# Graph attention and a sorted expert stage on one core: the split of s ahead of the softmax shift, idle products on TensorE, halves turned, a ring of 12 tiles, and the last group's scatters ahead of the first store

**Profile.** How to read it: one execution, slowest core, us unless ns; L and a number is a source line. 1 busy time by engine, 2 the same in 40 slices (tenths; PEclk the granted TensorE clock), 3 DMA queues, 4 the chain that set the end, 5 groups by cost and what they waited for, 6 DMA issues and landing times.

```text
span 378.0 us, 9357 instructions
## 1 busy us (share of the span) xinstructions
PE 313.7 (83%) x2349; PEld 282.1 (75%) x2356; DVE 244.6 (65%) x1056; ACT 247.2 (65%) x796; POOL 178.7 (47%) x203
## 2 busy tenths in 40 slices
PE   7787679888768443299899999999999999999970
PEld 4666467677655342199799989999999999999960
DVE  4756676999976997737655556555665655655540
ACT  3577466676765321278587877778878888778830
POOL 4839100175465377757644434444444444444540
PEclk9989585988985885579999999999999999999995
DMA  7981121319811011322212211222222212122100
GB/s 200 294 241 57 55 74 39 111 54 198 134 51 36 22 53 58 91 56 73 82 57 64 58 44 44 56 57 72 59 65 67 56 44 62 43 55 59 29 0 0
DMA packets 42231, 28.07 MB, mean 74 GB/s; under 512 B 5188, under 2 KB 40030, under 8 KB 42182
## 3 DMA queue, kind: packets, MB, share of 16 engines
q1 hardware_dynamic: 37222, 18.69, 20.4%
q0 software_dynamic: 4960, 8.80, 7.5%
HBM read 16.78 MB, written 12.23 MB: 77 GB/s over the span
## 4 chain that ended last, share of the span: by engine, by line
PE 57%; DVE 20%; DMA 7%; issue 5%; ACT 4%; POOL 3%; SPq 1%; POOLq 0%; ACTq 0%; DVEq 0%
PE at_ps L1371 20%; PE wh_ps L1350 17%; DVE rows L634 4%; DMA out_x<-o_sb,xt 3%; DMA xt<-sorted_rows 3%; DVE lrelu L607 3%; PE at_ps L1369 3%; PE q_ps L1275 3%; PE at_ps L1283 2%; PE q_ps L1340 2%; PE q_ps L1263 2%; PE q_ps L1266 2%; DVE less_max L612 1%; ACT hid L545 1%; PE q_ps L1261 1%
## 5 line engine op out<-in xcount | busy, mean ns | idle before, releaser
L345 POOL DMA_INDIRECT out_x<-o_sb,xt x91 | 89.8, 987 | 107.3 <-DVE o_sb L1170 100.4
L545 ACT ACTIVATE hid<-wh_ps,pair_w 128x128 f32<-128x128 f32 x364 | 103.4, 368 | 16.1 <-PE wh_ps L1350 15.7
L1371 PE MATMUL at_ps<-experts,hid 128*128 x728 | 111.5, 288 | 0.0
L1350 PE MATMUL wh_ps<-xnT,pair_w 128*128 128x128 f32 x728 | 98.9, 280 | 0.1
L1371 PEld LDWEIGHTS at_ps<-experts,hid 128*128 128x128 f32 x728 | 96.0, 192 | 2.6
L338 POOL DMA_INDIRECT sorted_rows<-rows,pos x64 | 61.9, 967 | 70.6 <-DVE pos L835 53.2
L1350 PEld LDWEIGHTS wh_ps<-xnT,pair_w 128*128 128x128 f32 x728 | 90.1, 195 | 0.6 <-issue 0.4
L843 DVE COPY pair_w<-experts 128x258 f32 x182 | 55.2, 303 | 28.5 <-issue 19.4
L1167 DVE SCALAR_TENSOR_TENSOR o_sb<-at_ps,xt 128x128 f32<-128x128 f32 x91 | 31.9, 351 | 54.5 <-PE at_ps L1371 54.2
L554 ACT ACTIVATE xn<-xt 128x128 f32<-128x128 f32 x91 | 44.4, 489 | 21.3 <-DMA xt<-sorted_rows 20.9
L1369 PE MATMUL at_ps<-experts,ones_bf 65*128 x182 | 41.0, 225 | 4.3 <-ACT hid L545 4.0
(11 more groups left out here) (198 smaller groups left out, 382.2 us busy)
## 6 DMA issues: line engine op xcount, KB each, us to landing
xt<-sorted_rows SPq DMA_DIRECT2D x91, 66.5 KB
xin<-in_x SPq DMA_DIRECT2D x8, 512.0 KB, 4.6
adj_sb<-in_adj SPq DMA_DIRECT2D x8, 512.0 KB, 4.5
sorted_rows<-no_row SPq DMA_DIRECT2D x1, 1862.0 KB, 17.7
out_x<-o_sb,xt POOLq DMA_INDIRECT x91
experts<-in_L_ffn_W SPq DMA_DIRECT2D x1, 1024.0 KB, 8.9
experts<-in_L_ffn_W SPq DMA_DIRECT2D x2, 512.0 KB, 8.7
sorted_rows<-rows,pos POOLq DMA_INDIRECT x64
```

The source lines that it names most:

```text
L345: nc.gpsimd.indirect_dma_start(out=out_v, out_offset=bass.IndirectOffsetOnAxis(ap=xt[:, n % XR, TOK:TOK + 1].bitcast(I32), axis=0), in_=o_ ...
L545: last = nc.scalar.activation(hid[:, n % WR, q, :], wh_ps[:, n % WR, q * P:(q + 1) * P], ACT.Gelu, bias=pair_w[:, n % WR, k, B1 + c:B1 + c ...
L1350: last = nc.tensor.matmul(wh_ps[:, n % WR, q * P:(q + 1) * P], pair_w[:, n % WR, k, c * P:(c + 1) * P], xnT[:, n % 2, :], start=True, stop ...
L1371: last = nc.tensor.matmul(at_ps[:, n % 2, cols], hid[:, n % WR, k * HC + c, :], experts[:, bass.ds(e, 1), W2C + c * P:W2C + (c + 1) * P], ...
```

**Starting point.**

| | us |
|---|---|
| median of 3 runs | 376.71 (373.24 to 379.16) |
| the profiled execution | 379.74 |
| its span, first to last instruction | 378.0 |
| mean granted clock of TensorE | 0.895 of 2.4 GHz |
| busy: PE, DVE, ACT, POOL | 313.7, 244.6, 247.2, 178.7 |

**Task.**

```
h  = layernorm(x);  Wh = h @ W;  s1 = Wh @ a1;  s2 = Wh @ a2
e  = leaky_relu(s1[:, :, None] + s2[:, None, :], 0.2)
x  = x + softmax(where(adj > 0, e, -9e15), axis=2) @ Wh

xn = layernorm(x);  probs = softmax(xn @ gate_w + gate_b)
top2_vals, top2_idx = top_k(probs, 2)
for each expert k:            # weight 0 where k is not among the two
    x += weight[k] * (gelu(xn @ W1[k] + b1[k]) @ W2[k] + b2[k])
```

**Change tried.**

- `split_s(i + 2)` stands ahead of `softmax_shift(i + 1)` in DVE's loop.
- The turn of s goes into half 1 of `q_ps`, and PE waits for ACT's copy of it only after the two mask products of half 0.
- For groups 3 and on `turn_x`, `copy_xT` and `project` take half 1 first.
- `keep_busy_later` runs products of ones into bank 0 of `wh_ps`: 6 ahead of `score(7)`, 12 ahead of `attend(7)`, 16 between the early table's turn and `count_ranks(7)`.
- The ring has 12 slots.
- POOL scatters all eight graphs of the last group ahead of the first store.

```
-XR = 8
+XR = 12
...
+        def turn_order(g):
+            return (0, 1) if g < 3 else (1, 0)
...
-            sort_rows(last, last + 2)
+            sort_rows(last, N_GRAPHS)
             for n in range(NT):
                 store_tile(n)
-                if last + 2 + n < N_GRAPHS:
-                    sort_rows(last + 2 + n, last + 3 + n)
...
-                act.wait_ge(xT_done, 2 * g + h + 1)
+                act.wait_ge(xT_done, 2 * g + 1 + turn_order(g).index(h))
...
-                nc.scalar.activation(s_rows[:, :], q_ps[0:32, 0:P], ACT.Copy).then_inc(s_ready, 1)
+                nc.scalar.activation(s_rows[:, :], q_ps[0:32, 512:512 + P], ACT.Copy).then_inc(s_ready, 1)
...
+                    copy_xT(i + 3, 1)
                     copy_xT(i + 3, 0)
-                    copy_xT(i + 3, 1)
...
+                if i + 2 < NG:
+                    split_s(i + 2)
                 if i + 1 < NG:
                     softmax_shift(i + 1)
-                if i + 2 < NG:
-                    split_s(i + 2)
...
+            def keep_busy_later(count):
+                pe.wait_ge(wh_ready, NG)
+                for _ in range(count):
+                    nc.tensor.matmul(wh_ps[:, 0, :], ones_bf[:, 0:P], ones_bf[:, :], start=True, stop=True)
...
-                for h in range(2):
+                for h in turn_order(g):
...
-                for k in range(GB):
-                    if k % 4 == 0:
-                        pe.wait_ge(xT_ready, 2 * g + 1 + k // 4)
+                for h in turn_order(g):
+                    pe.wait_ge(xT_ready, 2 * g + 1 + turn_order(g).index(h))
+                    for k in range(4 * h, 4 * h + 4):
...
-                pe.wait_ge(s_ready, g + 1)
                 pe.wait_ge(mask_ready, g + 1)
...
+                    if h == 0:
+                        pe.wait_ge(s_ready, g + 1)
...
             for i in range(NG):
+                if i + 3 == NG + 1:
+                    keep_busy_later(6)
                 if i + 1 < NG:
                     score(i + 1)
+                if i + 3 == NG + 2:
+                    keep_busy_later(12)
                 attend(i)
...
             turn_table(0)
+            keep_busy_later(16)
             count_ranks(NG - 1)
```

More of the change, by code:

```diff
@@ L1238, in project @@
                     pe.wait_ge(setup_act, 3)
-                for k in range(GB):
-                    if k % 4 == 0:
-                        pe.wait_ge(xT_ready, 2 * g + 1 + k // 4)
-                    dst, o = bank(wh_ps, k)
-                    last = nc.tensor.matmul(dst[:, o * WE:(o + 1) * WE], xT[:, k, :], w_ext[:, :], start=True, stop=True)
+                for h in turn_order(g):
+                    pe.wait_ge(xT_ready, 2 * g + 1 + turn_order(g).index(h))
+                    for k in range(4 * h, 4 * h + 4):
+                        dst, o = bank(wh_ps, k)
+                        last = nc.tensor.matmul(dst[:, o * WE:(o + 1) * WE], xT[:, k, :], w_ext[:, :], start=True, stop=True)
                 last.then_inc(wh_done, 1)
@@ L1254, in score @@
                     pe.wait_ge(rank_ready, g - 3)
-                nc.tensor.transpose(q_ps[0:32, 0:P], s_cols[:, :, :, :].bitcast(F32).rearrange("n h w g -> n (h w g)"),
+                nc.tensor.transpose(q_ps[0:32, 512:512 + P], s_cols[:, :, :, :].bitcast(F32).rearrange("n h w g -> n (h w g)"),
                                     ident[:, :]).then_inc(s_done, 1)
-                pe.wait_ge(s_ready, g + 1)
                 pe.wait_ge(mask_ready, g + 1)
```

**Outcome.** Change in run time: -4.0%.

| | median (range), us | executions |
|---|---|---|
| before | 377.37 (373.24 to 380.64) | 10 |
| after | 361.38 (361.12 to 362.67) | 10 |

The ratio is 0.9597, with a 95% interval of 0.9565 to 0.9629: 4% faster, 16 us by the medians. The ratio leaves out executions that took over 1.5% longer than the fastest of their kernel (two of the ten of before), and so is not the quotient of the medians. The profiled execution took 361.11 us, span 359.4. Forecast were 356.0, in a range of 350.5 to 362.5.

A forecast was written before the change was run, and what follows sets the result against it. Bound by a loop through all engines in the graph stage, and by PE's 2.12 us tiles with DMA waits in the expert stage. Gains 10.3 + 2.7 + 9.2 = 22.2 us off 378.2 gave 356.0 us, range 350.5 to 362.5.

The forecast's parts named there:

- first rival: Graph loop: every score and attend at 1.2 GHz, PE the path again, loop gain only 4.9 us; 361.4 us, chance 0.13.
- The fourth: Expert stage: the ring still runs dry for half of the stalls, 4.6 us missing; 360.6 us, chance 0.08.
- second rival: Idle products leave the clock at 1.2 GHz, or it falls before `chosen`; 2.7 us missing, 358.7 us, chance 0.12.
- Split first: Graph loop: with the split ahead of `leaky` PE starts 2.4 us sooner and `exp` becomes the path; gain 10.3 us.
- Halves and masks: Graph loop: shorter `score`, no longer last, and PE freed 0.8 us earlier under cover of `exp` or DVE; gain 0.
- Idle products: PE around the last groups: the 16 raise the clock for the last ranks, turn and first up products; gain 2.7 us.
- Ring of 12: Expert stage: 12 slots hide store-to-load trips of 7 us; gain 9.2 us, bounds 4.6 and 9.2.
- Scatters: POOL: all scatters of the last group delay the first store to 172.1, without stalling tile 12; cost 0, up to 3.
- The third: DVE in the graph loop: `split_s` waits for ACT's `copy_wh` ahead of `leaky`, about 5 us late; 386 us, chance 0.02.

The follow-up runs named there:

- first profile of before: The kernel before, unchanged, as first profiled: the profiled execution took 379.74 us, against a median of 376.71.
- second profile: The kernel before, unchanged, profiled once more: median 376.76 us, ratio 1.0056; the profiled execution took 377.54 us.
- 30 products: The changed kernel with 30 idle products in place of 16 ahead of the last ranks: 359.73 us, ratio 0.9559.
- the profile that holds the clock: The changed kernel with 40 idle products ahead of count_ranks(6), 30 for 16 ahead of the last ranks, 3 behind, late table's turn one tile later: 358.01 us.

**Why the prediction was right, and which terms were off.**

The side was right, the mechanisms of the loop and of the ring were the forecast ones, and the time was in the range. But 361.4 lies outside the 353 to 359 that the forecast gave itself; the range reached up to it on account of the first and fourth rivals, neither of which happened, and that is luck. The forecast of 356.0 lies 5.1 us below the profiled 361.11 because two terms of the sum were mis-sized, and for one of them, the idle products, the second rival's mechanism is what happened.

**Split first, 10.3.** Right: 9.7 by the first profile of before, 9.9 by the second. The chain was worked out as `exp` 2.3, transposes 5.3 to 5.4 and row sum 9.1 us after the split; in iteration 5 they came 2.28, 5.34 and 8.87 after it. By iteration, 3.3, 3.0, 0.8 and 3.2 were forecast and 2.5, 3.3, 0.5 and 3.3 measured. Iteration 0 missed, as `leaky` there took 4.05 us in place of the 3.6, and the split 0.51 in place of some 0.2. Both ran beside POOL's last operations on the biases b2, from 34.04 to 38.75. In the profiles with 30 products and with none, iteration 0 began some 2 us later for reasons ahead of the loop; the second `leaky` there began at 38.9 to 39.0, behind the end of POOL's last operation (38.4 to 38.5), and took 0.68, and the two together 2.13. So what slows DVE there goes with POOL's work. The changed kernel, then the one with 30 products:

```profile
35.15 2.15 POOL L370 TENSOR_TENSOR b_raw<-b_rest,b_part 65x1024 f32<-65x1024 f32 x1
...
35.24 4.05 DVE L608 SCALAR_TENSOR_TENSOR lrelu<-scores 128x512 f32<-128x512 f32 x2
...
37.37 1.38 POOL L372 COPY experts<-b_raw 1x1024 f32<-1x1024 f32 x1
```

```profile
37.52 2.13 DVE L608 SCALAR_TENSOR_TENSOR lrelu<-scores 128x512 f32<-128x512 f32 x2
```

0.5 from iteration 3 was not forecast.

**Halves and masks, 0.** Right beside the early split, for the reason given (`score` is no longer last), and shown by taking them back. ACT's wait ahead of `copy_xT` did go, from 0.81 us to 0.32 in iterations 2 to 4. By themselves they shorten the loop by 2.4 to 3.7 us, so that the parts don't add up: taking the split back cost 6.3 in the loop, adding it to the kernel before gave 10.3 by the second profile (135.71 to 125.39).

**Idle products, 2.7.** This term was mis-sized: 0.6 in the profiles, 0.8 in time. The mechanism is that of the second rival. I took 16 products at 0.43 us, 6.9 in all, nearly the whole wait of 7.28; they ran in 3.83 (at 0.2 to 0.4 each, as the clock rose beneath them), and left 3.12 us of idle time, behind which the clock fell while the ranks ran. (The working has 0.4 us to spare there, and its second rival over a microsecond; the first goes by 0.43 a product, which was the low clock's.) 30 products filled the gap, and with 40 more ahead of the ranks of the last but one group and three behind the last ranks the first tiles ran at 2.4 GHz. The 1.1, 1.0 and 0.5 of the working were thus there to be had: against the kernel before, the ranks up to the first turn take 2.19 for 3.20, and the first intervals between tiles are shorter by 1.0 and 0.4. Over the changed kernel that is 1.8 us; 1.2 more come from the early table and 0.4 from moving the late table's turn, in sum the 3.4.

**Ring of 12, 9.2.** This term was mis-sized as well: 5.8 by the second profile, 8.2 by the first. All waits of `normalise` for the DMA did go, but I sized it at the upper bound, from the execution that of four with this ring and order of scatters lost most (196.48 to 200.18 from first to last tile), while I set the sum against a base between that execution and the median. The stalls are where the two profiles of the kernel before differ, by 2.4 us: the prediction left open whether the surplus of 3.0 was waits that the change removes, and most of it was. The other, smaller part: of what the tiles take over 2.12 each, 1.6 us stay and not 0.7. The late table's turn now waits 0.49 us for DVE's `tile_cols`, as the tiles ahead of it came sooner.

**Scatters, 0.** Right, with the ring of 12: the first store went 12.45 us after the first turn, where 11.8 were worked out (172.1 less 160.3), and nothing stalled at tile 12. It went 4.7 us later than in the old order, not 7. With a ring of 8 the new order makes tile 8 wait and costs 1.7 to 5.4 us.

The account: 0.4 from the loop, 2.1 from the products and 3.4 from the ring are missing, 5.9 in all, and the base was 0.7 too high (378.2 for 377.54), which leaves 5.2 of the measured 5.1, the rest being rounding.

**The rivals.** The first gave 361.4, the very time measured, and it is not what happened. It had 4.9 us from the loop, which gave 9.7 to 9.9, and it had the products and the ring in full, which were not; that the misses add up to its number is chance. The clock was low in part of the loop, though. In the changed kernel's iteration 5:

```profile
105.70:108.10 2.40, 2.15 (x11) 1.05 (x9) 2.40 (x6) 1.44 (x5) 0.47 (x1) 1.00 0.09 28
108.10:110.30 2.20, 1.06 (x6) 0.70 (x5) 2.20 (x15) 2.20 (x8) 0.88 (x1) 1.00 0.00 0
110.39:110.50 0.11, 0.11 (x1) 0.11 (x2) 0.11 (x2) 0.11 (x1) 0.00 (x0) 1.00 0.00 0
110.54:112.20 1.66, 1.66 (x9) 1.36 (x8) 1.52 (x14) 0.79 (x2) 1.21 (x2) 0.50 0.12 41
112.10:114.00 1.90, 1.90 (x9) 1.88 (x9) 1.13 (x9) 1.01 (x3) 1.59 (x2) 0.52 0.21 72
```

`score` runs at 2.4 GHz, where in the kernel before it ran at 0.50:

```profile
114.20:122.00 7.80, 6.89 (x23) 4.61 (x24) 5.21 (x38) 4.40 (x12) 4.78 (x5) 0.50 0.10 35
```

In the changed kernel the transposes from the second on and `attend` run at 0.50 and 0.52. From the transposes to the row sum it takes 3.53 us, and took 3.66 before, so that the half clock is in both kernels. `exp` and not `score` being the path, it cost nothing new. The Trainium skill (TensorE: Matmul & The Clock Gate, Part 4: PE-mode transpose) says that transposes don't count as PE activity as other products do. No run here shows that this fall came of it: the clock fell between 110.50 and 110.54, some 0.13 us after the first of these transposes began and behind 1.23 us in which PE waited. And the transposes need not bring it down. In the profile that holds the clock from the last ranks but one on, whose loop has the same instructions up to there, it stayed up from 62.2 to 109.8 us, through three groups of transposes of 1.11 us for eight; the changed kernel reads 0.86 over the same stretch.

```profile
62.20:109.80 47.60, 37.00 (x254) 28.20 (x252) 45.73 (x252) 34.89 (x106) 24.04 (x25) 1.00 0.54 109
```

That also tests the first rival: with the clock up in iterations 2 to 4 the row sum of group 5 came 0.6 us sooner, and the loop ended at 126.00 for 125.79, no sooner. So the half clock there cost nothing in the end. What decides whether the clock falls in a given iteration stays open.

The third did not come: in the loop the split never waits for ACT (its one wait, 1.8 us, lies ahead of the loop and stands in the kernel before too). The fourth did not come: the waits of `normalise` for the DMA are gone.

**What to carry to other kernels.**

Two edits against the same wait don't add up: ask which chain is last after the first of them, and cost the second against that. A term made of stalls is to be sized from more than one execution, or set against the very execution that it was read from, since such stalls differ between executions (2.4 us between two of the kernel before). Work that was put in to raise the clock left the first tile's `up` at 2.04 to 2.05 us as long as PE waited in between, even for 0.94 us; look at the granted clock in the stretch of the instruction that is to profit, not in that of the filling.

**What the runs showed of the hardware.**

The clock can fall behind an idle time as well as in it. In the changed kernel it stood at 2.4 GHz from 144.00 to 147.30, with PE busy for 0.21 of these 3.3 us, and fell after 147.3, when PE was at work on the ranks. In the kernel that holds the clock it fell in the loop between 109.85 and 109.95, with PE idle from 108.6 to 110.38. With 30 products it fell behind the 0.94 us of waiting ahead of the first turn, though 6.65 us of products and the ranks had run just before. With three products of 0.27 us in that place, and 40 ahead of the ranks before, it stayed up; which of these did it was not tried.

The same elementwise work on DVE took longer while POOL did its own: two `leaky` of 128x512 took 4.05 us in the changed kernel beside POOL's work on the biases, 2.13 with 30 products, where only the first of them ran beside it, and 1.28 in iteration 5, behind all of that work.

The spread of the times went with the ring and the early split together: ten executions of the changed kernel lie within 1.6 us, ten of the kernel before within 7.4. With one of the two alone, four executions lie within 2.8 (ring of 12 alone), 3.2 (changed kernel, old split), 3.4 (split alone) and 3.4 (changed kernel, ring of 8). So some of the loop's waits may come and go as well; this is not settled.
